# Token tiles read in row order, residual and output rows in grouped order, in a pre-norm attention and gated FFN layer on eight cores

## The diff under test

`x_tile` reads 128 rows in their own order. A new function `grouped` views 128 rows so that position r*8+k is row k*16+r. It is used where residual tiles are loaded and where output tiles are stored; `y1_sc` stays in the order of the positions. The number of transfers, their sizes and the waits stay as they were.

```diff
--- before.py
+++ after.py
@@ -73,7 +73,12 @@
 
 def x_tile(x_own, t):
 
-    return x_own[t * 128:(t + 1) * 128, :].rearrange("(r k) f -> k r f", r=16)
+    return x_own[t * 128:(t + 1) * 128, :]
+
+
+def grouped(rows):
+
+    return rows.rearrange("(k r) f -> r k f", r=16)
 
 
 def step_groups(t):
@@ -422,8 +427,8 @@
                         load_qk(i)
                         load_v(i)
             e.wait_ge(s_pmm, 192)
-            e.dma_start(out=xr[0][:], in_=x_own[0:128, :]).then_inc(s_xr[0], 16)
-            e.dma_start(out=xr[1][:], in_=x_own[128:256, :]).then_inc(s_xr[1], 16)
+            e.dma_start(out=xr[0][:], in_=grouped(x_own[0:128, :])).then_inc(s_xr[0], 16)
+            e.dma_start(out=xr[1][:], in_=grouped(x_own[128:256, :])).then_inc(s_xr[1], 16)
             wait_units_stored(e, 47)
             e.dma_start(out=gu8[0][:], in_=gu_t[0]).then_inc(s_gu[0], 16)
             for i in range(2, NT):
@@ -434,10 +439,11 @@
                     e.wait_ge(s_app, NT + t - 1)
                     e.wait_ge(s_y1s[t % 2], 16 * (t // 2))
                     e.dma_start(out=xr[t % 2][:],
-                                in_=x_own[t * 128:(t + 1) * 128, :]).then_inc(s_xr[t % 2], 16)
+                                in_=grouped(x_own[t * 128:(t + 1) * 128, :])).then_inc(s_xr[t % 2], 16)
             e.wait_ge(s_app, 2 * NT - 2)
             e.wait_ge(s_y1s[1], 16 * 7)
-            e.dma_start(out=xr[1][:], in_=x_own[(NT - 1) * 128:NT * 128, :]).then_inc(s_xr[1], 16)
+            e.dma_start(out=xr[1][:],
+                        in_=grouped(x_own[(NT - 1) * 128:NT * 128, :])).then_inc(s_xr[1], 16)
 
             def load_gu(v):
                 pair, mat, _ = unit(v)
@@ -471,7 +477,7 @@
             def store_11(f, tt):
                 rows, cols = out_place(32 * f + 17 + 2 * tt)
                 e.wait_ge(s_o11, 8 * f + tt + 1)
-                e.dma_start(out=out_rows[rows, cols],
+                e.dma_start(out=grouped(out_rows[rows, cols]),
                             in_=c12[:, tt * 512:(tt + 1) * 512]).then_inc(s_os11, 16)
 
             def wait_chunk_done(j):
@@ -530,14 +536,14 @@
                     if out_chunk(o) == j - 1 and out_quarter(o)[0] != 11:
                         rows, cols = out_place(o)
                         e.wait_ge(s_oa, o + 1)
-                        e.dma_start(out=out_rows[rows, cols],
+                        e.dma_start(out=grouped(out_rows[rows, cols]),
                                     in_=ot[out_tile(o) % 4][:]).then_inc(
                             s_os[out_tile(o) % 4], 16)
                 if 57 <= j < 65:
                     store_11(0, j - 57)
             rows, cols = out_place(62)
             e.wait_ge(s_oa, 63)
-            e.dma_start(out=out_rows[rows, cols], in_=ot[47 % 4][:]).then_inc(s_os[47 % 4], 16)
+            e.dma_start(out=grouped(out_rows[rows, cols]), in_=ot[47 % 4][:]).then_inc(s_os[47 % 4], 16)
             for tt in range(8):
                 store_11(1, tt)
             for i in range(4):
```

## The computation

```python
# x: (1, 16384, 2048) f32, 16 heads of 128
def attn(x, wq, wk, wv, wo, inv_freq):          # x is layer-normed
    q = rope((x @ wq.T).reshape(b, s, 16, 128)); k = rope(...); v = ...
    scores = einsum('bshd,bstd->bsht', q, k) / sqrt(128)   # heads against heads, for each token
    attn = einsum('bsht,bstd->bshd', softmax(scores), v)
    return attn.reshape(b, s, 2048) @ wo.T
def ffn(h, gate_w, gate_scale, up_w, up_scale, down_w, down_scale):
    W = lambda w, s: (w.astype(f32) - 128.0) * s[:, None]  # 8-bit weights, 8192 inner
    return (silu(h @ W(gate).T) * (h @ W(up).T)) @ W(down).T
x = x + attn(layernorm(x), ...)
x = x + ffn(layernorm(x), ...)
```

## Where the time went without the edit

| | |
|---|---|
| median of 3 runs | 3434.02 us |
| profiled execution: span of the slowest core | 3428.8 us |
| spans of the eight cores | 3413.0 to 3428.8 us |
| TensorE busy | 3305.2 us, 96% of the span |
| VectorE, ScalarE, GpSimd busy | 51%, 29%, 5% |
| TensorE busy in the first of 40 slices of the span | 4 tenths |
| share of the chain that ended last: TensorE, DMA | 91%, 5% |
| share of that chain on token loads (`xrow<-x_own`) | 1% |

### Profiler output for the unedited kernel

The page is one execution under the profiler, slowest core; times in us unless marked ns, Lnnn a source line. Parts: engine busy times, 40 slices in busy tenths (PEclk is TensorE's granted clock), DMA queues, the critical chain, the costliest instruction groups (busy, mean ns, idle before and its releaser), DMA issues.

```text
span 3428.8 us, 48965 instructions; the slowest of 8 cores (3413.0 to 3428.8 us)
## 1 busy us (share of the span) xinstructions
PE 3305.2 (96%) x16022; PEld 1539.8 (45%) x16192; DVE 1764.9 (51%) x2785; ACT 1009.0 (29%) x1738; POOL 162.6 (5%) x156
## 2 busy tenths in 40 slices
PE   4999999999999999999999999999996999999998
PEld 2444444445554444444444444444442444444443
DVE  3300000027777777777777777777775035543255
ACT  3411111136664333433333333433341220011200
POOL 0000000000102000000000000000000010210131
PEclk9999999999999999999999999999998999999999
DMA  6564535235552345544554445544558677875566
GB/s 173 136 113 92 102 83 99 68 123 193 201 174 72 53 56 68 63 59 52 66 68 59 56 57 68 62 57 52 68 62 144 223 201 198 250 241 180 187 189 197
DMA packets 198022, 399.84 MB, mean 117 GB/s; under 512 B 45712, under 2 KB 119568, under 8 KB 191504
## 3 DMA queue, kind: packets, MB, share of 16 engines
q1 hardware_dynamic: 186256, 346.37, 46.1%
q0 software_dynamic: 9216, 33.56, 6.2%
q10 hardware_dynamic: 2304, 16.78, 1.2%
HBM read 312.77 MB, written 117.44 MB: 125 GB/s over the span
## 4 chain that ended last, share of the span: by engine, by line
PE 91%; DMA 5%; DVE 2%; issue 1%; SPq 1%; ACT 1%; POOL 0%; DVEq 0%; POOLq 0%; ACTq 0%
PE ps L1064 44%; PE ps L1092 21%; PE ps L936 19%; PE ps L1010 6%; DMA xrow<-x_own 1%; DMA y1b<-y_sc 1%; DMA uq<-wd_t 1%; DMA har<-a_sc 1%; DMA pw<-wv_t 0%; SPq L385 0%; PE ps L966 0%; PE ps L1023 0%; PE ps L987 0%; ACT aT L1208 0%; PE ps L997 0%
## 5 line engine op out<-in xcount | busy, mean ns | idle before, releaser
L1064 PE MATMUL ps<-x2q,ws 128*128 128x512 f16 x4096 | 907.6, 380 | 3.6 <-DVE yg L770 3.5
L1092 PE MATMUL ps<-wdb,har 128*128 128x512 bf16 x3512 | 776.5, 382 | 38.6 <-issue 19.9
L1064 PEld LDWEIGHTS ps<-x2q,ws 128*128 128x128 f16 x4096 | 400.4, 98 | 489.3 <-issue 7.2
L1092 PEld LDWEIGHTS ps<-wdb,har 128*128 128x128 bf16 x3584 | 351.5, 98 | 463.7 <-issue 45.0
L1064 PE MATMUL ps<-x2s,wq 128*128 128x512 f16 x2048 | 463.6, 379 | 0.0
L936 PE MATMUL ps<-xnT,pw 128*128 128x512 bf16 x2007 | 440.1, 380 | 2.1
L1245 ACT ACTIVATE m<-ps 128x512 f32<-128x512 f32 x256 | 152.6, 597 | 736.5 <-DVE hx L825 519.1
L703 DVE TENSOR_REDUCE nmx<-ps 128x4 f32<-128x512 f32 x64 | 43.3, 677 | 596.3 <-PE ps L987 595.9
L1064 PEld LDWEIGHTS ps<-x2s,wq 128*128 128x128 f16 x2048 | 200.1, 98 | 241.9
L936 PEld LDWEIGHTS ps<-xnT,pw 128*128 128x128 bf16 x2048 | 200.1, 98 | 241.9
L1183 ACT ACTIVATE wq<-gu 128x1024 f16<-128x1024 uint8 x264 | 263.1, 1046 | 0.0
(11 more groups left out here) (94 smaller groups left out, 2359.5 us busy)
## 6 DMA issues: line engine op xcount, KB each, us to landing
har<-a_sc SPq DMA_DIRECT2D x224, 512.0 KB, 5.1
a_sc<-hx SPq DMA_DIRECT2D x63, 896.0 KB, 18.2
gu<-gu_t SPq DMA_DIRECT2D x66, 512.0 KB, 5.1
xrow<-x_own SPq DMA_DIRECT2D x16, 1024.0 KB
xr<-x_own SPq DMA_DIRECT2D x16, 1024.0 KB, 6.8
y_sc<-xr ACTq DMA_DIRECT2D x16, 1024.0 KB, 3.9
uq<-wd_t SPq DMA_DIRECT2D x32, 512.0 KB, 17.8
y1b<-y_sc SPq DMA_DIRECT2D x64, 256.0 KB, 6.8
```

Source lines behind the costliest of these rows:

```text
L1064: ins = e.matmul(gu_bank(kb, b, p), lhs[:, c * 128:(c + 1) * 128], x2[:, c * 512:(c + 1) * 512], start=(c == 0), stop=(c == 7))
L1092: ins = e.matmul(bank(tt), har[j % 4][:, (tt // 4) * 2048 + cc * 512 + (tt % 4) * 128: (tt // 4) * 2048 + cc * 512 + (tt % 4 + 1) * 128], ...
```

## A guess before measuring

The prediction took the kernel to be bound by token loads until about 90 us, then by matmuls without a gap. 19 us from tiles 2 to 8 plus 2 to 4 from the first two gave 22 us less: 3412 us, range 3398 to 3431.

## Measured

New time over old: 0.9928, so faster.

The kernel after takes 0.9928 of the time of before, 95% interval 0.9911 to 0.9944, which is 25 us of 3431 (19 to 31). The medians over all runs can't be compared (3475.72 us after, 3431.33 us before, six runs each), because some executions ran with a lower TensorE clock on one die; every ratio here leaves them out. The profiled execution of after took 3403.67 us, its slowest core 3402.1 us where before it was 3428.8 us.

The account below looks back on a forecast made before the run.

Parts of the forecast that it names:

- The reading of a half share as half the engines: Token loads at the start: a DMA share of 0.51 to 0.55 means 8 of 16 engines work, the grouped source's outer size being 8.
- Twice the engines at the same rate each, tiles 2 to 8 take 20 us in place of 39: Loading phase: 7.34 MB of token tiles at 187 GB/s take 39 us, with twice the engines 20 us; 19 us saved.
- this cap: Loading phase: TensorE's 38.7 us of work from 20 us on can't end ahead of 60 us, where it now ends near 90.
- The first two tiles give 2 to 4 us more, since they hold up the first weights: Start of the kernel: the first two token tiles hold up the first weights (first transfer landed at 18.7 us); 2 to 4 us gained.
- Grouped residual loads and output stores hidden: From about 90 us on matmuls run without a gap, so these transfers are hidden, all but the last stores; nothing lost later.
- Its adverse case: Grouped transfers crowd few engines, or memory holds eight cores' reads: no gain at the start, last stores add some 10 us, 3444 us.

## Looking back

### Why the prediction was right, and in which terms it was not

**The measured gain and its cause.** The token loads in row order are the gain: with them alone changed the kernel took 0.994 of the time of before (0.992 to 0.996) and in an earlier measurement 0.9949 (0.9927 to 0.997), with the whole change 0.9937 (0.9919 to 0.9955) beside the former on the same chip, and with everything but them changed 0.9998. In the old order a token load's source was viewed as 8 x 16 rows, only half of the DMA engines moved it, and TensorE stood idle for 51 of the first 90 us; in row order all 16 move it, and tile 8 reaches TensorE at 69.36 us in place of 89.38 and the idle time falls to 31 us.

**The reading of a half share as half the engines: right, and shown by a series.** The prediction took a DMA share of 0.51 (the mean busy share of the core's 16 DMA engines) for 8 engines at work, since 8 is the outer size of the old pattern. With that size at 4, 8 and 16, the share between 36 and 58 us was 0.25, 0.51 and 1.03, and the last matmul of the last tile's transposes (the end of the loading phase) started at 203.8, 144.2 and 123.7 us. With the plain order (128 rows, no outer group) it was 1.01 and 122.0 us. The packet records of the same traces, counted every 0.02 us in that stretch on the slowest core, have a median of 4, 8, 16 and 16 packets in flight, which is what 4, 8, 16 and 16 engines with one packet each would give. The page "DMA: Bandwidth & Descriptors" of the Trainium skill, section "Why a DMA increments its semaphore by 16 and not by 1", states that such a transfer runs on the largest number of engines, at most 16, that divides the size of the slowest dimension (the outermost one larger than 1) on both sides. The traces agree: with 128 partitions on one side and 4, 8 or 16 on the other it gives 4, 8 and 16 engines.

**"Twice the engines at the same rate each, tiles 2 to 8 take 20 us in place of 39": right in effect, wrong in its terms.** The 39 us were mis-sized: in the kernel before, some 64 us passed from the issue of tile 2 (18.72) to the landing of tile 8 (83.1). Tile 8 itself was issued only at 34.5 us, behind issues that held the queue for up to 5.9 us each, and the 187 GB/s held only in part of that time. Between 24 and 44 us it was 143:

```profile
24.00:44.00 20.00, 7.04 (x43) 4.21 (x41) 6.98 (x14) 5.78 (x8) 0.00 (x0) 1.00 0.51 143
```

Between 60 and 72 us weights took part of the engines' time (share 1.03). The rate per engine is no constant either. In GB/s for each engine at work it was 17.5 (24 to 44 us) and 22.9 (36 to 58 us) before, and 21.1 and 17.5 in the same stretches after. With the outer size at 16 and neighbouring partitions reading rows 128 KB apart it was 14 in both. And the rate did not matter much: that kernel, with 230 GB/s between 24 and 44 us, reached the last transposes 1.7 us later than the one with 338 GB/s. After 30 us no token load holds up the tiles, and a tile takes 5.31 us: 0.89 us from the start of its transposes to the projection, 3.62 us of projection, and 0.80 us of waiting for ScalarE. So tile 8 came 20.0 us earlier because tiles now follow at that pace, not because a transfer took 19 us less. The prediction named this cap as TensorE's own work, 38.7 us from 20 us on, and put it at 60 us for tile 8. It was 69.4 us, because the first projection starts at 25.1 us and not at 20, tile 2 reaches TensorE only at 36.1 us, and each tile waits for ScalarE, whose 2.10 us of normalizing lie on the chain.

**"The first two tiles give 2 to 4 us more, since they hold up the first weights": wrong.** The first tile's transposes began at 14.0 us in place of 23.3, but the load of the first weights, issued at 2.25 us in both kernels on another queue, took 15.95 us in place of 16.40. The loads of tiles 2 to 7 wait for these weights, and so tile 2 was issued at 18.3 us in place of 18.7. What the term stood for was 0.4 us.

**The total.** The prediction was 3412 us, 22 us less; the last transposes came 22.2 us earlier, and the kernel as a whole ended some 25 us earlier by the first ratio (0.9928, 19 to 31 us), 22 by the second (0.9937). The agreement is in part luck. The forecast was 19 us from the transfers and 2 to 4 us from the first two tiles; measured were 20.0 us at tile 8, for another reason than the one given, and 0.4 us of these from the first two tiles. The 20.0 us are read on the slowest cores, where the last transposes came 20.7 us earlier (122.3 in place of 143.0); the 22.2 is the median of all eight.

**Grouped residual loads and output stores hidden: right.** A grouped residual load costs 0.55 us to issue in place of 0.33 and lands in 8.4 us in place of 6.8, and no engine waited for it; from the start of the last down matmul each core takes 10.7 to 10.8 us to its end in both. The prediction gave the plain residual load 5.2 us, but that median was taken over loads and stores of the tile together; nothing in its sum rests on it. Its adverse case, that these transfers crowd the engines or that eight cores' reads are held by memory, did not come: everything but the token loads changed gave 0.9998 (0.9982 to 1.0015), and each of the eight cores moved 331 to 340 GB/s between 24 and 44 us, in the same execution.

**What stays open.** Twice the whole change was set against the token loads alone, and each time the down projection was about 5 us shorter with grouped output rows than with plain ones (786.1 against 791.0 us, 786.5 against 791.2), but the kernels' times on one chip differ by 0.03%, far inside the intervals. The order of the output rows alone does not make the step: the kernel before, and the one with outer size 4, have plain output rows too and took 788.6 and 786.4 us. TensorE's waits for hidden rows are no explanation either (22.0 us with the whole change, 21.9 with the token loads alone, on the slowest cores). The step may also be the spread between executions: on that chip the median core's span ran from 3392.2 to 3402.1 us over five executions of the whole change, and from 3394.3 to 3402.3 over six with the token loads alone. Its cause was not sought.

### What to carry to other kernels

A DMA share that stands at a round fraction (0.51, 0.25 here) while one queue is busy and waited for can mean engines left idle: look at the outer size of the transfer's pattern, and where the order of rows is free, move an awkward order from the transfer that is waited for to transfers that are hidden. Price such a gain by the pace of the consumer (here 5.31 us a tile) and by each semaphore that gates the loads, not by bytes over bandwidth. A series in the pattern's outer size (4, 8, 16) costs one changed number a kernel and separates the number of engines from the order in memory.

### What the runs showed that was not expected

- Source rows of 8 KB that lie 128 KB apart keep the engines just as busy (share 1.02) and move 230 GB/s in place of 338. The share tells how many engines work, not how much they move.
- The issue itself takes longer when few engines serve a queue: the median issue of tiles 2 to 7 took 0.45 to 0.65 us with the plain order (four traces), 0.67 us with outer size 16, 1.9 us with 8 and 9.5 us with 4.
- A grouped pattern with outer size 16 adds about 0.2 us to each issue on the queue: 0.55 against 0.33 us for residual loads, 0.55 against 0.38 us for output stores.
